# A two-stage vision tower on one core: the second attention's inner norm from the variance of the norm in front, and a new written order of the second stage

## The chip, the cores and the metric

The kernel runs on one core of a Trainium2 chip. Five engines of that core work side by side, each through its own list of instructions in order: TensorE (PE in the profile; its weight loads are PEld), VectorE (DVE), ScalarE (ACT), GpSimd (POOL) and SyncE (SP, which issues the transfers here). They wait for one another by semaphores. The metric is the device time of one execution in microseconds: the median of three runs before is 1842.06 us (1841.2 to 1843.24).

## The reference, cut to what matters

64 images of 3 x 224 x 224 are turned into 196 tokens of 64 channels each, and then pass four residual layers:

```python
h = tok(x)                                   # patches, 64 channels
h = h + attn0(_layernorm(h))                 # 8 heads, softmax over tokens
h = h + experts(_layernorm(h))               # 8 experts, two of them per token
h = h + attn1(_layernorm(h))                 # low-rank linear attention and an MLP
h = h + routed_mlp(_layernorm(h))            # the better half of the tokens

def _layernorm(x):                           # eps = 1e-5, no gain, no offset
    return (x - mean(x)) / sqrt(var(x) + eps)

def attn1(x):                                # x is already a _layernorm
    h = layernorm(x, g1, b1)                 # the same norm again, with gain and offset
    ...
    fx = attn + x
    return mlp(layernorm(fx, g2, b2)) + fx
```

So `attn1` normalises a tensor that has just been normalised. Its mean over the channels is zero, and its variance is v/(v+eps), where v is the variance that the norm in front of it has measured.

## The kernel before

Images are worked on in 32 pairs. The token matrix of a pair lies as four groups (G) of 98 tokens by 64 channels (CH, C). The program has two stages. The first (functions named `body1`) does patches and the first attention for all pairs; the second (`body2`, on GpSimd `body`) does experts, second attention, MLP and routed MLP. The state between them stays on the chip in the tile `h`.

Both stages are software pipelines with an order written out by hand. Each engine has a body that is called once per iteration i; a line `at(lag, step)` in it does `step` for pair i - lag. So the sequence of the `at` lines is the order of the engine's instructions, word for word, and the lag says which pair is meant. Within an engine nothing overtakes; between engines only semaphores order the work. A pair needs some six iterations to pass through the second stage; in its middle, each iteration does one step of every kind, on six different pairs.

The norms are named by a letter: a (first attention), m (experts), 3 (in front of the second attention), 4 (the second attention's own), 5 (its MLP), 6 (routed MLP). A norm has three parts:

- statistics on VectorE (`ln_stats`, L1470 to L1482): four `bn_stats` (L1477), one per group, then four `bn_aggr` (L1481), which leave mean and variance in `mv`;
- the factor on GpSimd (`rstd_pow`, L476 to L482): variance plus eps (L480), then the power -0.5 (L482);
- the product: for norms m and 3 on GpSimd (`norm_apply`, L496 to L506, x minus mean, then times the factor), for 4, 5 and 6 on VectorE (`ln_apply`, L1484 to L1494, four `tensor_scalar` of 98 x 128, each doing minus mean and times factor for one group, the input read twice to fill two copies of 64 channels).

Norm 3 writes `x3`. Norm 4 reads `x3` and writes `n3`; TensorE turns it (`turn_l1`), ScalarE and VectorE split it into two parts (`hi_l1`, `lo_l1`), and the keys and queries of the second attention follow (`l1_k`, `l1_q`, `k_exp`, `q_exp`, `q_norm`). Norm 5 ends in `turn_l2` on TensorE.

Other names that are used below: `weigh` (L1621) multiplies expert outputs by the gate on VectorE, `sum_experts` (L549) adds the four products on GpSimd, `moe_out` and `add_experts` bring the sum back into `h`. `gate_scores` and `gate_weights` (L1627 to L1656) choose two experts per token, with an exponential on ScalarE in between (`gate_exp`, L1274). `l3_w`, `router_bias` (L1279), `l3_wi` and `store_w_i` bring the routing weights of the routed MLP from TensorE over ScalarE and TensorE to VectorE; `rank_tokens` (L1711) ranks them. `base_mlp` (L556, L558) adds what the MLP's output is added to.

LN and POW (L46, L47) count how often the semaphores `ln_n` and `pow_n` rise per pair; the code waits by them.

Of the kernel before, what the change touches and what calls it, by code (L numbers as in the profile page):

```python
# [97 lines left out]
def vit_tower(nc, a, out):  # L98
    B = a["x"].shape[0]
    NP = B // 2  # L100
    with ExitStack() as ctx:
# [354 lines left out]
        def _(pool):  # L456
# [127 lines left out]
            def body(i, live):  # L584
# [4 lines left out]
                at(3, sum_experts, 1)  # L589
                at(3, sum_experts, 2)  # L590
                at(3, sum_experts, 3)
                at(1, rstd_pow, "m")
                at(6, base_ffn)
# [1284 lines left out]
```

## Time and profile before

| | |
|---|---|
| median of three runs | 1842.06 us |
| the profiled execution, its own time | 1840.83 us |
| its span, first to last instruction | 1839.1 us |
| busy: PE / PEld / DVE / ACT / POOL | 94% / 69% / 78% / 71% / 52% of the span |
| instructions: PE / DVE / ACT / POOL | 13900 / 4940 / 3834 / 978 |
| TensorE's granted clock, mean | 0.97 |

The span has two stages with different limits. Up to about 940 us the first stage runs, with transfers at about 100 GB/s; from there on the second stage runs almost without transfers (1 to 7 GB/s), and VectorE's busy tenths go from 7 to 9. In the last two of the 40 slices of the page TensorE's granted clock stands at 0.7 and 0.5, while the pipeline empties. The shares of the span are means over these parts, so the change, which touches only the second stage, has to be read from the second stage.

A row of the timeline tells start, duration, engine, line, operation and tiles of an instruction or of a run of equal ones; the duration of an instruction is longer than its distance to the next one, since the engines overlap the end of one instruction with the start of the next.

### The profile page before, as it was taken

How to read it: one execution, taken by the hardware profiler on the slowest of the kernel's cores; microseconds unless marked ns; L12 is line 12 of the kernel's file. 1: busy time of each engine (PE TensorE's matmuls, PEld its weight loads, DVE VectorE, ACT ScalarE, POOL GpSimd, SP SyncE). 2: the span in 40 equal slices, each digit the busy share in tenths (PEclk: the TensorE clock that was granted, in tenths of full speed). 3: DMA queues.
4: the chain of work that ended last, by engine and by line, in shares of the span. 5: the costliest groups of instructions: out<-in, count | busy, mean ns of one | idle time of the engine just before them, and what ended most of it. 6: DMA issues, size and time to landing. Idle time of an engine off the chain costs nothing.

```text
span 1839.1 us, 42512 instructions
## 1 busy us (share of the span) xinstructions
PE 1728.6 (94%) x13900; PEld 1263.7 (69%) x13900; DVE 1442.8 (78%) x4940; ACT 1307.1 (71%) x3834; POOL 965.3 (52%) x978
## 2 busy tenths in 40 slices
PE   4999899899999999999989999999999999999976
PEld 3666667667667667667655777777777777777755
DVE  4667777777777777777756899999999999999973
ACT  0677577576776776776746788888888888888852
POOL 4555254444544544544215566666666666666642
PEclk8999999999999999999989999999999999999975
DMA  8574545556556546546220000000000000000000
GB/s 118 85 127 100 101 100 110 102 99 122 110 100 122 112 98 123 110 99 124 72 55 1 1 6 6 4 6 6 6 6 4 6 6 6 6 4 6 6 6 7
DMA packets 138857, 105.16 MB, mean 57 GB/s; under 512 B 45264, under 2 KB 125968, under 8 KB 138640
## 3 DMA queue, kind: packets, MB, share of 16 engines
q1 hardware_dynamic: 132656, 100.57, 28.4%
q10 hardware_dynamic: 5984, 1.89, 0.8%
q8 instruction: 113, 1.85, 0.5%
q14 instruction: 104, 0.85, 0.2%
HBM read 70.31 MB, written 32.11 MB: 56 GB/s over the span
## 4 chain that ended last, share of the span: by engine, by line
PE 60%; DVE 24%; ACT 7%; issue 6%; SPq 1%; DMA 1%; POOL 1%; DVEq 0%; ACTq 0%; POOLq 0%
PE bank L623 42%; PE bank L747 11%; DVE st L1477 4%; PE bank L769 3%; DVE prob_t L1493 3%; DVE prob_t L1711 2%; DVE mv L1481 2%; PE bank L699 2%; ACT L1264 2%; ACT hid L1242 2%; DVE n L1493 2%; DVE ctx_sb L1360 2%; DVE prob L1621 1%; DVE x_parts L1360 1%; DVE m_bd L1703 1%
## 5 line engine op out<-in xcount | busy, mean ns | idle before, releaser
L1157 ACT ACTIVATE prob<-bank,nmax 98x196 f32<-98x196 f32 x1024 | 421.4, 434 | 62.5 <-DVE nmax L1508 60.8
L526 POOL COPY hid<-x_sb 48x1568 f32<-48x1568 f32 x128 | 392.8, 3068 | 99.3 <-DVE y_a L1493 80.9
L1508 DVE TENSOR_REDUCE nmax<-bank 98x2 f32<-98x392 f32 x512 | 264.5, 558 | 99.8 <-PE bank L623 99.8
L1242 ACT ACTIVATE hid<-bank,b_c 128x392 f32<-128x392 f32 x512 | 274.4, 583 | 72.9 <-PE bank L623 70.2
L747 PEld LDWEIGHTS bank<-ident,prob 98*98 98x98 f32 x2048 | 179.2, 128 | 80.3 <-issue 46.0
L747 PE MATMUL bank<-ident,prob 98*98 98x98 f32 x2048 | 223.2, 252 | 10.6 <-DVE prob_t L1519 10.3
L623 PE MATMUL bank<-x_a,g_sb 64*98 64x196 f32 x2048 | 217.4, 341 | 6.0 <-ACT prob L1157 2.4
L1157 ACT ACTIVATION_READ_ACCUMULATOR prob<-bank,nmax 98x1 f32 x1024 | 222.2, 217 | 0.0
L623 PEld LDWEIGHTS bank<-x_a,g_sb 64*98 64x98 f32 x2048 | 159.9, 163 | 69.7 <-issue 55.1
L1168 ACT ACTIVATE prob_t<-bank 98x392 f32<-98x392 f32 x256 | 128.9, 503 | 103.5 <-PE bank L747 103.5
L480 POOL TENSOR_TENSOR ve_a<-mv_a,eps 98x4 f32<-98x4 f32 x32 | 6.4, 199 | 362.0 <-DVE mv_a L1481 362.0
L623 PE MATMUL bank<-x_parts,w_hi 128*128 128x392 f32 x512 | 193.7, 378 | 0.4 <-ACT hid L1242 0.3
L623 PE MATMUL bank<-prob_t,v_tok 98*64 98x392 f32 x1024 | 193.4, 498 | 0.7 <-DVE ctx_sb L1360 0.7
L623 PE MATMUL bank<-hid,w_t 128*64 128x392 f32 x1024 | 182.7, 499 | 0.0
L1542 DVE COPY ctx_t<-bank 128x392 f32<-128x392 f32 x128 | 72.1, 563 | 136.4 <-PE bank L623 136.3
L623 PE MATMUL bank<-x_parts,w_lo 128*128 128x392 f32 x512 | 174.7, 341 | 0.0
L1519 DVE COPY prob_t<-bank 98x392 f32<-98x392 f32 x256 | 142.5, 557 | 4.3 <-PE bank L747 4.2
L549 POOL TENSOR_TENSOR prob<-prob 128x392 f32<-128x392 f32 x96 | 98.2, 1023 | 86.7 <-DVE prob L1621 86.7
L482 POOL TENSOR_TENSOR rstd<-ve,half 98x4 f32<-98x4 f32 x128 | 132.7, 1036 | 10.0
L623 PEld LDWEIGHTS bank<-hid,w_t 128*64 128x64 f32 x1024 | 67.6, 136 | 86.0 <-issue 74.7
L623 PEld LDWEIGHTS bank<-prob_t,v_tok 98*64 98x64 f32 x1024 | 70.6, 137 | 58.3 <-issue 49.7
L1493 DVE TENSOR_SCALAR prob_t<-ctx_sb,mv,rstd 98x128 f32<-98x128 f32 x256 | 106.9, 479 | 1.4 <-POOL rstd L482 1.2
(242 smaller groups left out, 3785.8 us busy)
## 6 DMA issues: line engine op xcount, KB each, us to landing
x_sb<-in_x_dram SPq DMA_DIRECT2D x189, 196.0 KB, 5.9
ctx_scratch<-ctx_sb SPq DMA_DIRECT2D x128, 196.0 KB
ctx_r<-ctx_scratch SPq DMA_DIRECT2D x64, 392.0 KB, 4.4
v_scratch<-v_lin SPq DMA_DIRECT2D x32, 98.0 KB, 2.1
v_tok<-v_scratch SPq DMA_DIRECT2D x64, 49.0 KB
out_dram<-ctx_sb SPq DMA_DIRECT2D x64, 49.0 KB
x_sb<-in_x_dram ACTq DMA_DIRECT2D x3, 196.0 KB, 7.4
ctx_r<-in_L_ffn_W_dram SPq DMA_DIRECT2D x2, 192.0 KB
```

What stands on the lines that cost most here:

```text
L482: nc.gpsimd.tensor_tensor(rstd[n][:, :], ve[n][:, :], half[:, :], ALU.pow).then_inc(S[f"pow_{n}"], 1)
L526: nc.gpsimd.tensor_copy(dst, src[:, :, :, HALF_PX * half:HALF_PX * (half + 1)])\
L549: nc.gpsimd.tensor_tensor(prod[:, 0, :], prod[:, 0, :], prod[:, ep, :], ALU.add).then_inc(S["prod_sum"], 1)
L623: return nc.tensor.matmul(o, l, r, start=start, stop=stop)
L747: last = nc.tensor.transpose(bank[PT_BANK[t % 2]][0:CH, q * CH:(q + 1) * CH], p[:, 4 * hh + q, tc * CH:(tc + 1) * CH], ident[0:CH, 0:CH])
L1157: last = nc.scalar.activation(prob[c][0:CH, n * TOK:(n + 1) * TOK], bank[b][0:CH, i * TOK:(i + 1) * TOK], ACT.Exp, bias=nmax[c][:, n:n + 1 ...
L1168: nc.scalar.activation(prob_t[c][0:CH, q * 4 * CH:(q + 1) * 4 * CH], bank[6][0:CH, 0:4 * CH], ACT.Copy).then_inc(S["pt_act"], 1)
L1242: nc.scalar.activation(hid[:, ep % 2, q % 4, :], bank[FF1_BANK[q % 2]][:, 0:PAIR], ACT.Relu, bias=b1_c[:, q:q + 1]).then_inc(S["relu_done" ...
L1477: last = V.bn_stats(st[n][:, g, :], src(g))
L1493: last = V.tensor_scalar(o, x, mv[n][:, g, 0:1], rstd[n][:, g:g + 1], ALU.subtract, ALU.mult)
L1508: V.tensor_reduce(nmax[c][:, n:n + 3:2], bank[slot_banks("q", j, s // 2)[k % 2]][0:CH, 0:PAIR].rearrange("p (n t) -> p n t", n=2), AX_X, A ...
L1519: V.tensor_copy(prob_t[c][0:CH, q * 4 * CH:(q + 1) * 4 * CH], bank[1][0:CH, 0:4 * CH]).then_inc(S["pt_dve"], 1)
```

## The change

Norm 4 no longer has statistics. Its factor comes from what norm 3 left: v times rstd_3 squared, plus eps, to the power -0.5, in four small GpSimd operations (`rstd_twice`) right behind the factor of norm 3. The mean is taken as zero, so the product on VectorE is one `tensor_tensor` of 98 x 512 with the factor broadcast, in place of four `tensor_scalar`. Beside this the `at` lines of all four engines of the second stage stand in a new order. The first stage is unchanged.

```diff
-LN = {"a": 3, "m": 4, "3": 3, "4": 3, "5": 3, "6": 3}
-POW = {n: 3 if n in POOL_NORMS else 2 for n in LN}
+LN = {"a": 3, "m": 4, "3": 3, "4": 1, "5": 3, "6": 3}
+POW = {"a": 2, "m": 3, "3": 3, "4": 4, "5": 2, "6": 2}
...
+            def rstd_twice(j):
+
+                rstd_pow(j, "3")
+                tt = nc.gpsimd.tensor_tensor
...
+                tt(ve["4"][:, :], mv["3"][:, :, 1], rstd["3"][:, :], ALU.mult).then_inc(S["pow_4"], 1)
...
+                tt(ve["4"][:, :], ve["4"][:, :], rstd["3"][:, :], ALU.mult).then_inc(S["pow_4"], 1)
...
+                tt(ve["4"][:, :], ve["4"][:, :], eps[:, :], ALU.add).then_inc(S["pow_4"], 1)
...
+                tt(rstd["4"][:, :], ve["4"][:, :], half[:, :], ALU.pow).then_inc(S["pow_4"], 1)
...
-                at(3, rstd_pow, "3")
...
+                at(5, base_mlp)
+                at(3, rstd_twice)
                 at(3, norm_apply, "3")
-                at(3, rstd_pow, "4")
...
-                elif n == "4":
-                    ln_stats(n, j, lambda g: x3[:, g, :], "ln_3", LN["3"] * (j + 1))
...
                 if n == "4":
-                    ln_apply(n, j, lambda g: x3[:, g, :],
-                             lambda g: n3[:, g, 0:2 * C].rearrange("p (k c) -> p k c", k=2), "l1_g", j)
+
+                    dve.wait_ge(S["pow_4"], POW["4"] * (j + 1))
+                    dve.wait_ge(S["ln_3"], LN["3"] * (j + 1))
+                    at_least(dve, S["l1_g"], j)
+                    tt(n3[:, :, 0:2 * C].rearrange("p g (k c) -> p g k c", k=2),
+                       x3[:, :, :].unsqueeze(2).to_broadcast([CH, G, 2, C]),
+                       rstd["4"][:, :].unsqueeze(2).unsqueeze(3).to_broadcast([CH, G, 2, C]),
+                       ALU.mult).then_inc(S["ln_4"], 1)
```

What stands where is shown at three places, as the built programs list it (buffer numbers kept, the waits in brackets). VectorE before, from norm 4's statistics to its product and the ranks behind it; `st_4`, `mv_4` are norm 4's statistics, `st_5`, `mv_5` norm 5's, `n3` the product of norm 4, `ctx_sb0` holds `fx`, `prob_t1` the routing ranks and, in the piece after this one, `prob_t0` norm 5's output:

```order
L1477 BN_STATS st_4<-x3 98x6 [waits ln_3]
L1477 BN_STATS st_4<-x3 98x6 x3
L1481 BN_AGGR mv_4<-st_4 98x2 [waits ln_4]
L1481 BN_AGGR mv_4<-st_4 98x2 x3
L1360 TENSOR_TENSOR ctx_sb0<-bank5,x3b 98x256 [waits l2_base,ln_5,l1_x3b,l1_attn]
L1477 BN_STATS st_5<-ctx_sb0 98x6 [waits l1_fx]
L1477 BN_STATS st_5<-ctx_sb0 98x6 x3
L1481 BN_AGGR mv_5<-st_5 98x2 [waits ln_5]
L1481 BN_AGGR mv_5<-st_5 98x2 x3
L1493 TENSOR_SCALAR n3<-x3,mv_4,rstd_4 98x128 [waits l1_g,pow_4]
L1493 TENSOR_SCALAR n3<-x3,mv_4,rstd_4 98x128 x3
L1711 SCALAR_TENSOR_TENSOR prob_t1,rank_w<-prob_t1,w_i,tie_tok 98x196 [waits l3_wis]
```

VectorE in the changed kernel, around the same place (lines are 14 further down):

```order
L1374 TENSOR_TENSOR ctx_sb0<-bank6,base2 98x256 [waits l3_base,l2_base,l2_out]
L1708 COPY w_i<-bank0 98x4 [waits l3_wi]
...
L1374 TENSOR_TENSOR ctx_sb0<-bank5,x3b 98x256 [waits l2_base,ln_5,l1_x3b,l1_attn]
L1491 BN_STATS st_5<-ctx_sb0 98x6 [waits l1_fx]
L1491 BN_STATS st_5<-ctx_sb0 98x6 x3
L1495 BN_AGGR mv_5<-st_5 98x2 [waits ln_5]
L1495 BN_AGGR mv_5<-st_5 98x2 x3
L1374 TENSOR_TENSOR n3<-x3,rstd_4 98x4x128 [waits l1_g,ln_3,pow_4]
L1725 SCALAR_TENSOR_TENSOR prob_t1,rank_w<-prob_t1,w_i,tie_tok 98x196 [waits l3_wis]
L1725 SCALAR_TENSOR_TENSOR prob_t1,rank_w<-prob_t1,w_i,tie_tok 98x196 x3
L1507 TENSOR_SCALAR prob_t0<-ctx_sb0,mv_5,rstd_5 98x128 [waits l2_xt,pow_5]
```

Eight statistics instructions are gone, four products have become one, and the copy of `w_i`, which stood behind norm 3's statistics, now stands behind the add that makes `h4` (here `ctx_sb0<-bank6,base2`).

GpSimd before, from norm 3's factor to `base_mlp`, behind which norm m's product follows; `base2` is `base_mlp`'s, `x3` norm 3's product, `centred` norm m's:

```order
L480 TENSOR_TENSOR ve_3<-mv_3,eps 98x4 [waits pow_3,ln_3]
L482 TENSOR_TENSOR rstd_3<-ve_3,half 98x4 [waits pow_3]
L496 TENSOR_TENSOR x3<-h,mv_3 98x256 [waits ln_4,l1_x3b,pow_3]
L500 TENSOR_TENSOR x3<-x3,rstd_3 98x256 [waits pow_3]
L480 TENSOR_TENSOR ve_4<-mv_4,eps 98x4 [waits pow_4,ln_4]
L482 TENSOR_TENSOR rstd_4<-ve_4,half 98x4 [waits pow_4]
L480 TENSOR_TENSOR ve_5<-mv_5,eps 98x4 [waits pow_5,ln_5]
L482 TENSOR_TENSOR rstd_5<-ve_5,half 98x4 [waits pow_5]
L480 TENSOR_TENSOR ve_6<-mv_6,eps 98x4 [waits pow_6,ln_6]
L482 TENSOR_TENSOR rstd_6<-ve_6,half 98x4 [waits pow_6]
L556 TENSOR_TENSOR base2<-h,ctx_sb0 98x256 [waits l2_h4,l1_fx]
L558 TENSOR_TENSOR base2<-base2,mb2_b 98x256 [waits l2_base]
```

GpSimd in the changed kernel, the same stretch:

```order
L571 TENSOR_TENSOR base2<-h,ctx_sb0 98x256 [waits l2_h4,l1_fx]
L573 TENSOR_TENSOR base2<-base2,mb2_b 98x256 [waits l2_base]
L480 TENSOR_TENSOR ve_3<-mv_3,eps 98x4 [waits pow_3,ln_3]
L482 TENSOR_TENSOR rstd_3<-ve_3,half 98x4 [waits pow_3]
L491 TENSOR_TENSOR ve_4<-mv_3,rstd_3 98x4 [waits pow_4,ln_4,pow_3]
L493 TENSOR_TENSOR ve_4<-ve_4,rstd_3 98x4 [waits pow_4]
L495 TENSOR_TENSOR ve_4<-ve_4,eps 98x4 [waits pow_4]
L497 TENSOR_TENSOR rstd_4<-ve_4,half 98x4 [waits pow_4]
L511 TENSOR_TENSOR x3<-h,mv_3 98x256 [waits ln_4,l1_x3b,pow_3]
L515 TENSOR_TENSOR x3<-x3,rstd_3 98x256 [waits pow_3]
L511 TENSOR_TENSOR centred<-h,mv_m 98x256 [waits ln_m,pow_m]
L521 TENSOR_TENSOR prob_t0<-centred,rstd_m 98x4x64 [waits xm_t,pow_m]
```

The two wide adds of `base_mlp` have moved from behind the factors of norms 5 and 6 to in front of norm 3's factor; the factor of norm 4 is made before `x3`; norm m's three wide steps now stand in front of norm 5's factor.

ScalarE before, around the gate's exponential; `prob_t1` is `router_bias`, `ctx_r00` the MLP's `l2_gelu`, `hid` are the `relu` steps:

```order
L1286 ACTIVATE ctx_r00<-bank6,m1_bias 128x392 [waits l2_ff]
L1279 ACTIVATE prob_t1<-bank0,br_b 98x392 [waits l3_rank,l3_w]
L1286 ACTIVATE ctx_r00<-bank6,m1_bias 128x392 [waits l2_ff]
L1242 ACTIVATE hid<-bank1,b1_c 128x392 [waits ff2_ready,ff1_ready]
L1242 ACTIVATE hid<-bank7,b1_c 128x392 [waits ff1_ready]
L1274 ACT_TABLE_LOAD
L1274 ACTIVATE gexp<-gexp 98x32 [waits gate_link]
L1242 ACTIVATE hid<-bank1,b1_c 128x392 [waits ff1_ready]
L1242 ACTIVATE hid<-bank7,b1_c 128x392 [waits ff1_ready]
```

ScalarE in the changed kernel, the same stretch:

```order
L1300 ACTIVATE ctx_r00<-bank6,m1_bias 128x392 [waits l2_ff]
L1256 ACTIVATE hid<-bank1,b1_c 128x392 [waits ff2_ready,ff1_ready]
L1256 ACTIVATE hid<-bank7,b1_c 128x392 [waits ff1_ready]
L1300 ACTIVATE ctx_r00<-bank6,m1_bias 128x392 [waits l2_ff]
L1288 ACT_TABLE_LOAD
L1288 ACTIVATE gexp<-gexp 98x32 [waits gate_link]
L1256 ACTIVATE hid<-bank1,b1_c 128x392 [waits ff1_ready]
L1256 ACTIVATE hid<-bank7,b1_c 128x392 [waits ff1_ready]
L1293 ACTIVATE prob_t1<-bank0,br_b 98x392 [waits l3_rank,l3_w]
L1256 ACTIVATE hid<-bank1,b1_c 128x392 [waits ff2_ready,ff1_ready]
```

`router_bias` has moved from between the two `l2_gelu` to behind the exponential and two more `relu`; the second `l2_gelu`, which waits for TensorE, now stands right in front of the exponential. On TensorE the matmuls that feed it (`l2_in` for the second half) and `l3_w` have moved from in front of `ff1` 0 to behind `moe_out`.

## Rows read from the trace of the kernel before

**Rows 1.** Ten pairs: stretch, length; busy us of PE, PEld, DVE, ACT, POOL

```profile
1300.00:1557.10 257.10, 246.21 (x1872) 192.93 (x1870) 242.00 (x1021) 213.59 (x411) 165.32 (x240) 1.00 0.03 5
```

**Rows 2.** Timeline, VectorE: start us, us, engine; first `gate_scores` step, pairs 5 and 32

```profile
1045.43 0.19 DVE L1360 TENSOR_TENSOR gs<-bank,bg_b 98x32 f32<-98x32 f32 x1
...
1739.99 0.19 DVE L1360 TENSOR_TENSOR gs<-bank,bg_b 98x32 f32<-98x32 f32 x1
```

**Rows 3.** Waits of the same ten pairs: us in total, times, longest us

```profile
PE bank L699 <- DVE prob_t L1493: 8.9, 10, 0.9
PE bank L623 <- DVE x_parts L1360: 2.0, 10, 0.2
DVE qmax L1685 <- ACT ql L1270: 2.5, 10, 0.2
```

**Rows 4.** Timeline, VectorE, one pair, around norm 4

```profile
1333.67 0.41 DVE L1360 TENSOR_TENSOR ctx_sb<-bank,base 98x256 f32<-98x256 f32 x1
1334.00 0.34 DVE L1694 COPY q_t<-bank 64x196 f32<-64x196 f32 x1
...
1336.23 0.61 DVE L1477 BATCH_NORM_STATS2 st<-x 98x6 f32<-98x64 f32 x4
...
1337.28 0.42 DVE L1360 TENSOR_TENSOR ctx_sb<-bank,x3b 98x256 f32<-98x256 f32 x1
...
1338.68 1.09 DVE L1493 TENSOR_SCALAR n<-x,mv,rstd 98x128 f32<-98x128 f32 x4
1339.69 0.42 DVE L1711 SCALAR_TENSOR_TENSOR prob_t<-prob_t,w_i,tie_tok 98x196 f32<-98x196 f32 x1
```

**Rows 5.** By line, ten pairs, VectorE: ns minimum/median/maximum

```profile
L1493 DVE TENSOR_SCALAR prob_t<-ctx_sb,mv,rstd x80: 335/341/882, 1315.3 to 1551.4; 98x128 f32<-98x128 f32 x80
L1493 DVE TENSOR_SCALAR n<-x,mv,rstd x40: 319/342/344, 1313.0 to 1545.1; 98x128 f32<-98x128 f32 x40
...
L1360 DVE TENSOR_TENSOR above<-above,tie_exp x10: 424/424/426, 1303.8 to 1535.2; 98x256 f32<-98x256 f32 x10
L1360 DVE TENSOR_TENSOR comb<-gexp,gmax x10: 191/192/195, 1307.0 to 1538.4; 98x32 f32<-98x32 f32 x10
L1360 DVE TENSOR_TENSOR comb<-comb x10: 604/608/610, 1307.4 to 1538.8; 98x32 f32<-98x32 f32 x10
```

**Rows 6.** Groups by line, ten pairs, VectorE: busy us, mean ns

```profile
L1493 DVE TENSOR_SCALAR prob_t<-ctx_sb,mv,rstd 98x128 f32<-98x128 f32 x80 | 32.9, 473 | 0.0
```

**Rows 7.** Timeline, GpSimd, the same pair: norm 3, then `base_mlp`

```profile
1331.70 0.20 POOL L480 TENSOR_TENSOR ve<-mv,eps 98x4 f32<-98x4 f32 x1 [0.67 <-DVE mv L1481]
1331.98 1.02 POOL L482 TENSOR_TENSOR rstd<-ve,half 98x4 f32<-98x4 f32 x1
1333.08 0.61 POOL L496 TENSOR_TENSOR x<-h,mv 98x256 f32<-98x256 f32 x1
1333.77 0.61 POOL L500 TENSOR_TENSOR x<-x,rstd 98x256 f32<-98x256 f32 x1
...
1341.63 0.73 POOL L556 TENSOR_TENSOR base<-h,ctx_sb 98x256 f32<-98x256 f32 x1
```

**Rows 8.** Timeline, VectorE: the four products of norm 5

```profile
1341.06 2.19 DVE L1493 TENSOR_SCALAR prob_t<-ctx_sb,mv,rstd 98x128 f32<-98x128 f32 x4
```

**Rows 9.** Chain that ended last, after pair 32: start us, us, what

```profile
1748.06 0.61 DVE st L1477 x4
```

**Rows 10.** Timeline, the gate's exponential: TensorE (`moe_out`), ScalarE, VectorE

```profile
1329.08 0.91 PE L623 MATMUL bank<-ident,prob 128*98 128x64 f32 x8
...
1328.65 0.58 ACT L1286 ACTIVATE ctx_r<-bank,m_bias 128x392 f32<-128x392 f32 x1
...
1330.20 1.28 ACT L1274 ACT_TABLE_LOAD   x1
1331.49 0.23 ACT L1274 ACTIVATE gexp<-gexp 98x32 f32<-98x32 f32 x1
...
1332.03 0.19 DVE L1645 SCALAR_TENSOR_TENSOR gexp<-rank_e,gexp 98x32 f32<-98x32 f32 x1
```

More of the change, by code:

```diff
@@ L171, in vit_tower @@
         NORMS = "am3456"
-        st = {n: sb(f"st_{n}", [CH, G, 6]) for n in NORMS}
-        mv = {n: sb(f"mv_{n}", [CH, G, 2]) for n in NORMS}
+        st = {n: sb(f"st_{n}", [CH, G, 6]) for n in "am356"}
+        mv = {n: sb(f"mv_{n}", [CH, G, 2]) for n in "am356"}
         ve = {n: sb(f"ve_{n}", [CH, G]) for n in NORMS}
@@ L587, in at @@
                         step(i - lag, *args)
[L589 to L593, printed above, removed]
-                at(3, rstd_pow, "3")
+                at(5, base_mlp)
+                at(3, rstd_twice)
                 at(3, norm_apply, "3")
-                at(3, rstd_pow, "4")
+                at(1, norm_apply, "m")
                 at(4, rstd_pow, "5")
                 at(5, rstd_pow, "6")
-                at(4, base_mlp)
-                at(1, norm_apply, "m")
+                at(3, base_attn)
+                at(2, sum_experts, 1)
                 at(6, route)
                 at(6, finish_pair)
-                at(3, base_attn)
+                at(5, base_ffn)
+                at(2, sum_experts, 2)
+                at(2, sum_experts, 3)
+                at(0, rstd_pow, "m")
             run_lagged(pool, NP, DEPTH, body)
@@ L1088, in body2 @@
                 at(3, l1_kt)
+                at(4, l2_in, 0)
                 at(1, gate_mm)
-                at(5, l3_w)
-                at(4, l2_in, 1)
+                at(3, l1_g)
                 at(1, ff1, 0)
@@ L1095, in body2 @@
                 at(2, moe_out)
-                at(3, l1_g)
-                at(5, l3_wi)
-                at(4, l2_out)
+                at(4, l2_in, 1)
+                at(5, l3_w)
                 at(1, ff1, 1)
                 at(3, l1_qm)
+                at(4, l2_out)
                 at(1, ff1, 2)
+                at(5, l3_wi)
                 at(1, turn_gate)
@@ L1124, in body2 @@
                 at(2, l1_k)
-                at(1, spread_gate, 3)
                 at(1, ff1, 6)
+                at(0, turn_xm)
+                if i == 0:
+                    body1(NP + DEPTH1 - 2, lambda lag: lag >= DEPTH1 - 1)
+                    pe.wait_ge(S["pt_dve"], 8 * NP)
+                    pe.wait_ge(S["pt_act"], 8 * NP)
+                    pe.wait_ge(S["ctx_norm"], 4 * NP)
                 at(2, l1_q)
+                at(5, l3_out)
+                at(1, ff1, 7)
             pe.wait_ge(S["exp_done"], 16 * NP)
@@ L1324, in body2 @@
                     body1(NP + DEPTH1 - 2, lambda lag: lag >= DEPTH1 - 1)
+                at(4, hi_l3)
                 at(3, l2_gelu, 0)
-                at(4, router_bias)
-                at(3, l2_gelu, 1)
                 at(0, relu, 0)
                 at(0, relu, 1)
+                at(3, l2_gelu, 1)
                 at(0, gate_exp)
@@ L1332, in body2 @@
                 at(0, relu, 3)
+                at(4, router_bias)
                 at(0, relu, 4)
@@ L1803, in at @@
                         step(i - lag, *args)
+                at(3, lo_l1)
+                at(5, norm_apply, "6")
+                at(2, weigh, 0)
+                at(2, weigh, 1)
+                at(6, select_tokens)
                 at(3, k_max)
                 at(3, q_shift)
-                at(6, select_tokens)
                 at(6, add_b2)
+                at(0, norm_stats, "m")
                 at(4, lo_l2)
-                at(0, norm_stats, "m")
                 at(3, q_norm)
@@ L1817, in body2 @@
                 at(3, k_norm)
+                at(5, lo_l3)
                 at(1, gate_scores)
```

35 lines of the change are left out of this document (13 added, 22 removed).

## The prediction

> **What bounds the kernel now.** The change touches only the second stage, so I cut that stage out first. The first `gate_scores` step starts at 1045.43 us for pair 5 and at 1739.99 us for pair 32 [rows 2]: 27 pairs in 694.56 us, 25.72 us a pair. Then the busy times of ten pairs [rows 1], a tenth of each: TensorE 24.62, VectorE 24.20, ScalarE 21.36, GpSimd 16.53 us of 25.71. Two engines are nearly full, and the waits say which of them is behind. TensorE's 1.09 idle us a pair are two waits for VectorE: 0.89 for norm 5's product and 0.20 for a split part. VectorE has one wait that counts, 0.25 us a pair for ScalarE's `q_exp` [rows 3]; the rest of its 1.5 us lies in gaps of some hundredths between instructions that wait for one another. So VectorE sets the period of 25.72 us, and TensorE is 1.1 us behind it. What VectorE loses, the period loses, until TensorE is full.
>
> **The change part by part.**
>
> *Statistics of norm 4.* VectorE goes from 1336.23 to 1337.28 through them [rows 4]: 1.05 us a pair, removed. Behind them the queue moves up whole.
>
> *The product.* The four `tensor_scalar` go from 1338.68 to 1339.69 [rows 4]: 1.01 us. The one `tensor_tensor` of 512 elements is not in the trace. With two operands in SBUF, 32 elements take 192 ns and 256 take 424 ns [rows 5], 1.04 ns per element; 256 more than that make 690 ns. The next instruction starts about 80 ns before such a one ends (1333.67 + 0.41 against 1334.00 [rows 4]), so it holds the queue for 0.61 us. Lower end 0.42 us (the 256-element row as it stands), upper end 1.22 us, when it starts behind a wide GpSimd step of 0.61 us [rows 7]. I take 0.61: saved 0.40 us.
>
> The Trainium skill has a rule that speaks against this swap. VectorE: DVE Perf Modes, section on the TRN2 errata, gives an SBUF-to-SBUF step 58 cycles plus one per element, halved for an fp32 `tensor_scalar` but not for `tensor_tensor`: as an estimate from that page, 4 x 127 ns before and 594 ns after, a loss of 0.09 us. The four products here stand 0.25 us apart, twice that estimate, so I stay with the rows; by the page VectorE would end 0.49 us a pair higher than below.
>
> *GpSimd's hold.* VectorE's steps on SBUF tiles are longer while GpSimd runs a wide step. The eight products of norms 5 and 6 have a median of 341 ns, a maximum of 882 [rows 5] and a mean of 473 [rows 6]; norm 5's four take 2.19 us [rows 8], with `base_mlp`'s first add starting at 1341.63 [rows 7] in their midst. That is 8 x 0.132 = 1.06 us a pair. A step of 32 elements takes 608 instead of 192 ns [rows 5], just when norm 3's product runs: 0.42 us. The tiny steps of the factors seem not to hold: norm 4's four products, which stand among them, never took more than 344 ns [rows 5]. The new order takes `base_mlp` away from norm 5's product and puts four tiny steps between norm 3's factor and its product, so both overlaps should go. What remains of other overlaps I don't count. Against that the wide product now comes near norm m's three wide steps. Ends: 0 and 1.48 us; I take 1.0.
>
> VectorE's need becomes 25.72 - 1.05 - 0.40 - 1.0 = 23.3 us a pair.
>
> *GpSimd's chain.* Norm 4's factor gains two small steps, 0.28 us each as `ve` to power shows (1331.70 to 1331.98), and the whole chain from norm 3's statistics to a finished `x3` is 0.28 + 1.10 + 3 x 0.28 + 1.10 + 0.69 + 0.61 = 4.62 us, by the distances and the last duration in [rows 7]. VectorE before needed 6.98 us from there (1331.70) to `n3` (1338.68); without the statistics and the 0.42 of hold it needs 5.5. So `x3` and the factor are 0.9 us early, and the added steps cost nothing; with that cover gone each late microsecond is one of VectorE's. In front of the chain stands `base_mlp` now, about 1.5 us, with nothing to wait for but tiles of the iteration before.
>
> *TensorE.* Nothing is added or removed. Its wait for norm 5's product (0.89) goes, since VectorE is there 0.4 + 1.0 us sooner after the `fx` statistics, and then TensorE is full: 24.62 us as counted. It is the next bound, above VectorE's 23.3.
>
> *ScalarE and the gate.* The second `l2_gelu` (0.58 us) stood ahead of `moe_out`; in the new order its matmuls stand behind it. `moe_out` ends at 1329.99; two matmuls (I take 0.5), gelu, table load 1.28 and the exponential 0.23 behind that end at about 1332.6, and VectorE wants the result at 1332.03 [rows 10]. That is a new wait of up to 0.6 us on VectorE, where there was 0.31 us to spare. I take it whole; with it VectorE stands at 23.9, still under TensorE, so it costs little as long as the hold does go.
>
> *The sum.* I put the new period at 24.7 us: TensorE's 24.62, and 0.1 for waits that don't hide. 27 pairs x 1.02 = 27.5 us. Pairs 1 to 4, where the pipeline fills, I give 2. After pair 32 the chain that ended last still runs on VectorE through norm 4's statistics and product [rows 9], twice, and TensorE cannot be the bound there: 2 x 1.45 = 2.9. Together 32.4. From the profiled execution, 1840.83 us (span 1839.1 and 1.7 around it), that gives 1808.4; the median of the runs is 1.2 us longer, so the forecast is 1810 us, minus 1.7%.
>
> **The rivals.**
>
> *B, TensorE is not the bound.* The busy time of matmuls counts ends that are modelled, and weight loads fill only 19.29 us a pair [rows 1]. Then VectorE's need with the new wait sets the period, 24.0 us: 27 x 1.72 + 4.9 = 51, 1791 us. For it: waits of TensorE under about 0.2 us are hidden inside the modelled durations. Against it: the two waits above already add up to all of the idle time that TensorE shows. The Trainium skill, Perfetto Trace Analysis, Identifying the Most-Contended Engine, says this in general: matmul busy time is a bad measure of headroom, the busy share of weight loads a good one. By that rule TensorE stands at 75% here and would not bind; no row here tells which.
>
> *C, the cover is used up.* GpSimd's hold does not go but moves (VectorE 24.26), the product waits 0.6 us behind norm m's steps, and the gate's wait of 0.6 comes on top: 25.46. 27 x 0.26 + 4 = 11, 1831 us. For it: norm m's three wide steps now stand directly behind `x3`, when `n3` is due. Against: `n3` is due 0.9 us after `x3`, and centring and the first of the two products are over in about 1.4.
>
> *D, slower.* GpSimd works in order. If the last `sum_experts`, norm m's factor and `base_mlp` are still ahead of it when norm 3's statistics are ready, 1.0 + 1.4 + 1.5 us stand in front of a chain of 4.62, VectorE waits for `n3` some 3.0 us, and 23.3 + 3.0 = 26.3: 27 x 0.58 = 16 us lost, 3 gained in the end, 1855 us. It decides from 2.4 us of lateness on (25.72 - 23.3). Against it: GpSimd is idle for 9 us a pair and in the old order waited for these statistics for 0.67 us [rows 7].
>
> *E, no change.* The wait moves: TensorE is coupled to VectorE and ScalarE at almost every step, and the slack of 1.1 us is eaten by ScalarE's chain behind `l1_k`. Period 25.6 to 25.7, 1840 us.
>
> **How the numbers follow.** Forecast 0.48, B 0.17, C 0.20, D 0.07, E 0.08. The likeliest time is 1810 us; its own range, periods of 24.4 to 25.0, is 1802 to 1818. The range for 8 in 10 runs from B's 1791, rounded down, to C's 1831 and a little beyond: 1790 to 1835. What a measurement of this kernel can tell from no change is about 0.2%, 3.7 us. Faster by more: forecast, B and C, 0.85; within: E, 0.08; slower: D, 0.07.
>
> **What the profile after would show.** The distance of the `gate_scores` steps over 27 pairs should be 24.7 us. VectorE's wide product about 0.69 us if nothing holds it, 1.2 or more if norm m's steps do. The products of norms 5 and 6 with a mean near 341 ns if the hold is gone, near 470 if not. TensorE's wait for norm 5's product gone from the list of waits, and TensorE busy over 98% in mid-stage; if it is 95% again with a shorter period, B was right. VectorE waiting for `gexp` of ScalarE up to 0.6 us a pair. GpSimd's wait in front of norm 3's factor tells of D: if there is none and VectorE waits at `n3`, D has come. The forecast is wrong if the period is above 25.3, or if VectorE shows more than 1.5 us a pair of waits for ScalarE or GpSimd.

## The result and the profile after

The changed kernel takes 1789.36 us (median of four runs, 1788.51 to 1791.84) beside 1842.63 us (four runs, 1841.2 to 1843.24) for the kernel before on the same chip: ratio 0.9714, 95% interval 0.9697 to 0.9731. It is faster by 53 us where 32 were forecast, and 0.64 us below the range's lower end. The profiled executions, 1840.83 and 1790.11 us, differ by 50.7 us, and so do their spans (1839.1 and 1788.4); the readings below account for those.

The first `gate_scores` step for pairs 5 and 32 again, from the timeline of VectorE after:

```profile
1042.92 0.19 DVE L1374 TENSOR_TENSOR gs<-bank,bg_b 98x32 f32<-98x32 f32 x1
...
1694.07 0.19 DVE L1374 TENSOR_TENSOR gs<-bank,bg_b 98x32 f32<-98x32 f32 x1
```

27 pairs in 651.15 us are 24.12 us a pair, 1.61 less than before [rows 2]. So 43.4 us come from these 27 pairs, 2.5 from the pairs up to the fifth, and 4.8 from what follows pair 32 (1788.4 - 1694.07 = 94.3 us, before 99.1).

The busy time of ten pairs after (stretch, length, then PE, PEld, DVE, ACT and POOL with their counts, granted clock, DMA share, GB/s):

```profile
1300.00:1541.20 241.20, 241.20 (x1872) 196.60 (x1872) 210.20 (x911) 213.43 (x411) 171.64 (x260) 1.00 0.03 6
```

TensorE has no gap left. A tenth of each: 24.12 for TensorE, 21.02 for VectorE, before 24.62 and 24.20 [rows 1]. TensorE's work is the same 1872 matmuls, and its busy time has still fallen by 0.50 us a pair. The waits of VectorE in that stretch (us in total, times, longest); for TensorE the view lists none:

```profile
DVE gexp L1659 <- ACT gexp L1288: 8.7, 10, 0.9
DVE x_parts L1374 <- ACT x_parts L1160: 5.1, 10, 0.5
DVE ctx_sb L1374 <- PE bank L637: 3.5, 10, 0.4
DVE m_bd L1717 <- PE bank L1012: 2.9, 10, 0.3
```

It is VectorE that waits now, 2.0 us a pair, where before TensorE waited for VectorE [rows 3]. In the chain of work that ended last, TensorE's share of the span is 91% after, 60% before; the page's line of after:

```profile
PE 91%; DVE 4%; issue 1%; ACT 1%; POOL 1%; DMA 1%; SPq 1%; POOLq 0%; DVEq 0%; ACTq 0%
```

VectorE around norm 4's product, one pair after:

```profile
1340.85 0.42 DVE L1374 TENSOR_TENSOR ctx_sb<-bank,x3b 98x256 f32<-98x256 f32 x1
1341.30 0.60 DVE L1491 BATCH_NORM_STATS2 st<-ctx_sb 98x6 f32<-98x64 f32 x4
1341.94 0.38 DVE L1495 BATCH_NORM_AGGREGATE mv<-st 98x2 f32<-98x6 f32 x4
1342.24 0.66 DVE L1374 TENSOR_TENSOR n<-x,rstd 98x512 f32<-98x512 f32 x1
1342.82 0.41 DVE L1725 SCALAR_TENSOR_TENSOR prob_t<-prob_t,w_i,tie_tok 98x196 f32<-98x196 f32 x1
...
1344.19 1.11 DVE L1507 TENSOR_SCALAR prob_t<-ctx_sb,mv,rstd 98x128 f32<-98x128 f32 x4
```

The wide product holds the queue for 0.58 us (1342.24 to 1342.82), the four before took 1.01 [rows 4]. GpSimd in the same pair, from `base_mlp`'s second add on:

```profile
1334.41 0.74 POOL L573 TENSOR_TENSOR base<-base,mb_b 98x256 f32<-98x256 f32 x1
1335.28 0.20 POOL L480 TENSOR_TENSOR ve<-mv,eps 98x4 f32<-98x4 f32 x1
...
1337.49 1.05 POOL L497 TENSOR_TENSOR rstd<-ve,half 98x4 f32<-98x4 f32 x1
...
1339.21 0.61 POOL L515 TENSOR_TENSOR x<-x,rstd 98x256 f32<-98x256 f32 x1
1339.78 0.62 POOL L511 TENSOR_TENSOR centred<-h,mv_m 98x256 f32<-98x256 f32 x1
1340.48 1.19 POOL L521 TENSOR_TENSOR prob_t<-centred,rstd_m 98x256 f32<-98x256 f32 x2
...
1344.40 1.01 POOL L482 TENSOR_TENSOR rstd<-ve,half 98x4 f32<-98x4 f32 x1
```

The chain behind norm 3's statistics takes 4.54 us (1335.28 to 1339.82) and is done 2.4 us ahead of the wide product; norm m's three wide steps are over at 1341.67, before the product starts. Beside norm 5's products only the power of a factor runs. By line, VectorE, ten pairs after (ns minimum/median/maximum):

```profile
L1507 DVE TENSOR_SCALAR prob_t<-ctx_sb,mv,rstd x80: 336/340/347, 1320.1 to 1540.2; 98x128 f32<-98x128 f32 x80
...
L1374 DVE TENSOR_TENSOR comb<-comb x10: 191/194/195, 1313.4 to 1530.4; 98x32 f32<-98x32 f32 x10
...
L1374 DVE TENSOR_TENSOR n<-x,rstd x10: 657/658/662, 1318.1 to 1535.2; 98x512 f32<-98x512 f32 x10
```

The hold is gone from these steps: the maximum of norms 5 and 6 is 347 ns (before 882, mean 473 [rows 5, 6]), `comb<-comb` is at 194 ns (before 608). The gate's exponential, ScalarE after:

```profile
1334.12 0.59 ACT L1300 ACTIVATE ctx_r<-bank,m_bias 128x392 f32<-128x392 f32 x1 [0.36 <-PE bank L637]
1334.72 1.28 ACT L1288 ACT_TABLE_LOAD   x1
1336.02 0.23 ACT L1288 ACTIVATE gexp<-gexp 98x32 f32<-98x32 f32 x1
```

It ends at 1336.25, and VectorE, which in [rows 10] came after it, now waits 0.87 us a pair for it.

### The profile page after: what moved, and what is told of

It reads as the page before. It is cut to its first block, busy times and chain, and to the rows that moved or that the text cites. A ratio compares the mean times of both kernels' runs of the same rounds, so it can differ in the third digit from the quotient of the medians.

```text
span 1788.4 us, 42223 instructions
## 1 busy us (share of the span) xinstructions
PE 1714.1 (96%) x13900; PEld 1274.6 (71%) x13900; DVE 1342.6 (75%) x4588; ACT 1305.7 (73%) x3834; POOL 984.9 (55%) x1042
## 4 chain that ended last, share of the span: by engine, by line
PE 91%; DVE 4%; issue 1%; ACT 1%; POOL 1%; DMA 1%; SPq 1%; POOLq 0%; DVEq 0%; ACTq 0%
PE bank L637 70%; PE bank L761 11%; PE bank L783 4%; PE bank L713 3%; PE bank L1048 1%; SPq L385 1%; PE bank L925 1%; PE bank L981 0%; DMA ctx_r<-in_L_ffn_W_dram 0%; PE bank L705 0%; PE bank L805 0%; PE bank L999 0%; DVE bdq L1441 0%; ACT prob L1171 0%; DVE prob_t L1507 0%
## 5 line engine op out<-in xcount | busy, mean ns | idle before, releaser
L482 POOL TENSOR_TENSOR rstd<-ve,half 98x4 f32<-98x4 f32 x96 | 98.8, 1030 | 7.5
L637 PEld LDWEIGHTS bank<-x_parts,w_hi 128*128 128x128 f32 x512 | 97.7, 191 | 3.9 <-ACT hid L1256 2.6
```

Source lines behind the costliest of these rows:

```text
L482: nc.gpsimd.tensor_tensor(rstd[n][:, :], ve[n][:, :], half[:, :], ALU.pow).then_inc(S[f"pow_{n}"], 1)
L637: return nc.tensor.matmul(o, l, r, start=start, stop=stop)
```

## The experiments

Two questions were open. What bounds the changed kernel: theory T says TensorE, whose real need is 24.12 us or less; the rival says VectorE's loop. And what of the change pays: the algebra, the order as a whole, or one thing in it, GpSimd's hold. Periods are read like the one above; busy times are per pair, from windows of ten pairs. The runs stand beside runs of the kernel before on the same chip, 1836 to 1843 us by chip, so their ratios compare better than their medians.

| run | us, median | ratio to before, 95% interval | period | PE busy | DVE busy |
|---|---|---|---|---|---|
| changed kernel | 1789.36 | 0.9714 [0.9697, 0.9731] | 24.12 | 24.12 | 21.02 |
| e1_stats_back | 1798.81 | 0.9794 [0.9774, 0.9815] | 24.26 | 24.26 | 21.84 |
| e4_less_tensor | 1777.74 | 0.9673 [0.965, 0.9696] | 23.69 | 23.69 | 20.94 |
| e8_gate_early | 1790.53 | 0.9736 [0.9713, 0.976] | 24.10 | 24.10 | 21.03 |
| e6_tensor_order | 1793.69 | 0.9755 [0.9731, 0.9778] | 24.26 | 24.20 | 21.06 |
| e2_algebra_only | 1823.06 | 0.992 [0.9902, 0.9938] | 25.09 | 24.70 | 22.27 |
| e3_order_only | 1840.31 | 1.0017 [1.0005, 1.0029] | 25.72 | 24.57 | 23.57 |
| e5_base_moved | 1827.87 | 0.9942 [0.9924, 0.9959] | 25.28 | 24.68 | 23.71 |
| e9_algebra_base | 1803.9 | 0.9799 [0.9783, 0.9814] | 24.46 | 24.27 | 21.58 |
| e7_base_back | 1802.29 | 0.9801 [0.9774, 0.9829] | 24.41 | 24.24 | 21.63 |
| e10_order_dve_pool | 1859.03 | 1.0094 [1.0079, 1.0109] | 26.21 | 24.67 | 21.08 |
| e11_order_pe_act | 2014.52 | 1.0944 [1.0926, 1.0963] | 31.69 | 28.14 | 22.42 |

### What bounds the changed kernel

**e1_stats_back.** The changed kernel with norm 4's eight statistics instructions back on VectorE; nothing reads what they leave.

```diff
-LN = {"a": 3, "m": 4, "3": 3, "4": 1, "5": 3, "6": 3}
+LN = {"a": 3, "m": 4, "3": 3, "4": 3, "5": 3, "6": 3}
...
                 at(4, norm_stats, "6")
+                at(2, norm_stats, "4")
```

> The changed kernel, with norm 4's eight statistics instructions put back on VectorE at their old place (the result is not used). Theory T (TensorE sets the period of 24.12 us, VectorE has room): VectorE gets 1.05 us more a pair, and it waited about 2 us a pair (gate exponential 0.87, split part 0.51, add 0.35, m_bd 0.29), so the period stays at 24.1 to 24.3 and the time at 1789 to 1797 us. Theory R (VectorE still sets the period, with the gate's wait in it): 27 x 1.05 = 28 us more, about 1818 us.

Ten pairs:

```profile
1300.00:1542.60 242.60, 242.60 (x1874) 196.59 (x1872) 218.44 (x992) 214.29 (x411) 171.92 (x260) 1.00 0.03 6
```

0.82 us a pair more on VectorE cost 0.14 us a pair: VectorE has slack, as T has it. The time, 1798.8, lies just above T's range. Pair 5's `gate_scores` starts at 1047.4 instead of 1042.9, and what follows pair 32 is 1.9 us longer. Of the 4.5 us ahead of pair 5, 3.6 lie between the first steps of pairs 1 and 2: there TensorE's granted clock was 0.50 from 960 to 965 us and 0.72 from 965 to 970, where the changed kernel had 0.97 and 1.00, so it ran longer at 1.2 instead of 2.4 GHz. That the statistics cause this is not shown; e3, which has them too, has 1.00 in both stretches.

**e4_less_tensor.** The changed kernel without the low half of the weights in the first products of the two MLPs, four matmuls a pair.

```diff
-                mm2(bank[b][:, 0:PAIR], hi[:, k * 128:(k + 1) * 128], lo[:, k * 128:(k + 1) * 128],
-                    x[:, :]).then_inc(S[ready], 1)
+                mm(bank[b][:, 0:PAIR], hi[:, k * 128:(k + 1) * 128], x[:, :]).then_inc(S[ready], 1)
```

> The changed kernel without the low half of the weights in the first products of the two MLPs (that part of the sum is left out): four matmuls a pair less, each 0.18 us from start to start, 0.71 us. Theory T (TensorE sets the period): 24.12 - 0.71 = 23.4 us a pair unless ScalarE or VectorE come in at once, 1770 us. Theory R (VectorE or a chain of waits sets it): unchanged, 1787 to 1790 us.

```profile
1300.00:1536.90 236.90, 236.90 (x1832) 190.74 (x1830) 209.43 (x911) 212.30 (x411) 171.24 (x261) 1.00 0.03 6
```

40 matmuls fewer in ten pairs, period 0.43 us shorter: less work on TensorE shortens the period, so TensorE binds. It gave 0.43 and not the 0.71 that was expected, with no gap in the row. From start to start the turns of `prob_t` now take 0.16 us a pair longer, and the step in front of the `k_t` matmuls 0.09: TensorE begins to wait again, under its counted time, so the next bound is near.

**e8_gate_early.** The second `l2_in` on TensorE ahead of `ff1` 0 and the second `l2_gelu` on ScalarE ahead of the first two `relu`, so that the gate's exponential is early again.

```diff
+                at(4, l2_in, 1)
                 at(1, ff1, 0)
...
                 at(2, moe_out)
-                at(4, l2_in, 1)
...
                 at(3, l2_gelu, 0)
+                at(3, l2_gelu, 1)
                 at(0, relu, 0)
                 at(0, relu, 1)
-                at(3, l2_gelu, 1)
```

> The changed kernel with the second l2_gelu taken out of the gate's way: on TensorE its matmuls stand in front of ff1 0, on ScalarE it stands in front of relu 0. Theory T: VectorE's wait for the gate's exponential goes from 0.87 to about 0.3 us a pair, and the period stays at 24.1, since TensorE sets it; 1787 to 1791 us. Theory G (that wait is part of what sets the period): 0.5 us a pair less, 23.6, 1775 us.

The 0.87 us of wait for the exponential are gone from VectorE's list, which still adds up to 2.0 us a pair (0.47 of it now in front of `store_w_i`, 0.33 at `h`), and the period is 24.10. The new wait cost nothing: it lay under TensorE.

**e6_tensor_order.** TensorE alone: `l1_g` behind `ff1` 0, `turn_l1` ahead of `spread_gate` 2; on ScalarE `hi_l1` ahead of `store_gate` 2.

```diff
-                at(3, l1_g)
                 at(1, ff1, 0)
...
+                at(3, l1_g)
...
-                at(1, spread_gate, 2)
                 at(2, turn_l1)
+                at(1, spread_gate, 2)
...
-                at(0, store_gate, 2)
                 at(1, hi_l1)
+                at(0, store_gate, 2)
```

> The changed kernel with two steps moved on TensorE, so that plain fp32 matmuls stand together: l1_g behind ff1 0 (in front of moe_out), turn_l1 in front of the third spread_gate (and on ScalarE hi_l1 in front of the third store_gate). In the changed kernel the first split matmul behind a plain one takes 0.26 to 0.28 us to the next, others 0.18. Theory T (TensorE's start-to-start time is the period): two such places less, 0.18 us a pair, 23.94 us, 5 us less in all, ratio to the changed kernel 0.997. Theory N (another chain is as long as TensorE's): 24.1 us or more, no gain.

No gain, 24.26 us, as theory N has it: a miss for theory T's idea that these two places on TensorE cost the period time in the changed order. TensorE now shows 0.06 us a pair of idle time; which chain holds it is not shown.

### What of the change pays

**e2_algebra_only** and **e3_order_only.** The two halves: the new algebra in the order of before, and the order of after with norm 4 computed as before.

```diff
-                at(3, rstd_pow, "3")
+                at(3, rstd_twice)
                 at(3, norm_apply, "3")
-                at(3, rstd_pow, "4")
...
-                at(2, norm_stats, "4")
```

(These are the `at` lines of e2, whose order is otherwise the old one. e3 keeps the three removed lines in the new order, with the statistics behind those of norm 6.)

> The order of before, with the new way to norm 4's factor and the one wide product. Theory T: VectorE sets the period there, 25.72 - 1.05 - 0.36 = 24.3 us with all of GpSimd's hold left, TensorE's need of 24.12 just below it; 24.3 to 24.5 us a pair, 1842 - 27 x 1.3 - 5 = about 1802 us. Theory C (the busy time of TensorE as counted before, 24.62, is its need): 1808 us or more. Theory O (only the order matters): within 5 us of 1842.

> The new order with norm 4 as it was before (own statistics, factor behind norm 3's product on GpSimd, four products). Theory T: without GpSimd's hold VectorE needs 25.72 - 1.9 = 23.8 us and TensorE 24.12, but norm 4's longer chain comes through GpSimd late, behind norm 3's product: 24.2 to 24.9 us a pair, 1797 to 1815 us. Theory A (only the work taken from VectorE matters): above 1830 us.

Alone the halves give 0.64 and 0.00 us a pair, together 1.61. The periods that theory T gave for either were missed; that the order alone leaves the time over 1830 us (A) came true. e2's 1823 us lies where C put it, but its period of 25.09 is not C's 24.62 either. Groups by line of VectorE, ten pairs (busy us, mean ns), e2 first:

```profile
L1507 DVE TENSOR_SCALAR prob_t<-ctx_sb,mv,rstd 98x128 f32<-98x128 f32 x80 | 28.8, 422 | 0.0
L1374 DVE TENSOR_TENSOR ql<-ql,qmax 98x128 f32<-98x128 f32 x20 | 13.7, 684 | 0.7
```

and e3:

```profile
L1493 DVE TENSOR_SCALAR prob_t<-ctx_sb,mv,rstd 98x128 f32<-98x128 f32 x80 | 22.3, 342 | 0.3
L1493 DVE TENSOR_SCALAR n<-x,mv,rstd 98x128 f32<-98x128 f32 x40 | 21.3, 591 | 0.0
L1360 DVE TENSOR_TENSOR ql<-ql,qmax 98x128 f32<-98x128 f32 x20 | 5.8, 292 | 0.7
```

In the old order the hold stays (products 422, and `ql<-ql,qmax` at 684, 292 in e3). In the new order it moves from norms 5 and 6 onto norm 4's four products, 591 instead of 342 ns, since these now stand beside norm m's wide steps. VectorE is still busy 0.63 us a pair less than before, but its new wait for the gate's exponential, 0.86 us, uses that up. TensorE in e3 waits in turn for both products:

```profile
PE bank L699 <- DVE prob_t L1493: 6.0, 10, 0.6
PE bank L699 <- DVE n L1493: 5.5, 10, 0.6
```

**e5_base_moved** and **e9_algebra_base.** One `at` line of the new order, `base_mlp` ahead of norm 3's factor, in the otherwise old order of all engines: e5 with the old algebra, e9 with the new.

```diff
+                at(5, base_mlp)
                 at(3, rstd_pow, "3")
...
-                at(4, base_mlp)
```

> The kernel before with one step moved: base_mlp on GpSimd stands in front of norm 3's factor, as in the changed order, nothing else. Theory H (GpSimd's wide steps hold VectorE's products, and VectorE sets the period before): the products of norms 5 and 6 go from 473 to about 345 ns, VectorE loses 1.06 us a pair, period 24.7 us, 27 x 1.06 = 28 us less. Theory P (the products are long for another reason): 473 ns as before, 1842 us. Theory W (the hold goes, but a chain of waits as in the run with the new algebra alone takes its place): products near 345 ns and a period of 25 or more.

> The new algebra in the old order of all engines, and of the order one step alone: base_mlp stands in front of norm 3's factor on GpSimd, as in the run where the old algebra had it there. Theory A (the two gains add): the algebra alone took 0.64 us off the period of 25.72 and the moved step 0.45, together 24.6 us a pair, about 1806 us, ratio 0.981. Theory J (they pay more together, since with both VectorE's loop falls below TensorE's need): 24.1 to 24.3 us, 1790 to 1798 us. Theory M (the hold only moves on, to norm m's centring and product, which then stand beside the products of norms 5 and 6): 24.9 us or more, over 1813 us, with products of norms 5 and 6 at a mean of 420 ns or more.

VectorE of e5, then of e9:

```profile
L1493 DVE TENSOR_SCALAR prob_t<-ctx_sb,mv,rstd 98x128 f32<-98x128 f32 x80 | 28.0, 416 | 0.0
L1360 DVE TENSOR_TENSOR comb<-comb 98x32 f32<-98x32 f32 x10 | 1.9, 192 | 0.3
```

```profile
L1507 DVE TENSOR_SCALAR prob_t<-ctx_sb,mv,rstd 98x128 f32<-98x128 f32 x80 | 22.2, 339 | 0.0
L1374 DVE TENSOR_TENSOR ql<-ql,qmax 98x128 f32<-98x128 f32 x20 | 10.1, 505 | 0.7
```

In e5 `base_mlp` no longer stands beside the products, but norm m's centring and product do, so the hold falls only from 473 to 416 ns; `comb<-comb` is free of it (608 to 192), while `gexp<-rank_e,gexp` ahead of it goes from 194 to 516. Together VectorE is busy 0.49 us a pair less, and the period is 0.45 shorter, 25.28: neither H's free products nor P's unchanged ones were met, W's period of 25 or more was, but with the hold still there. In e9, with VectorE's statistics out of the way, the products stand beside nothing wide: 339 ns, no hold, period 24.46, between the theory that the gains add (24.6) and the one that they pay more together (24.3). So the algebra and one line moved bring 1.27 of the 1.61 us a pair, without the rest of the order.

**e7_base_back.** The reverse: the changed kernel with `base_mlp` behind norm 6's factor.

```diff
-                at(5, base_mlp)
...
                 at(5, rstd_pow, "6")
+                at(4, base_mlp)
```

> The changed kernel with base_mlp on GpSimd behind norm 6's factor again, where it stood before. Theory H: the hold comes back on the products of norm 5 or 6 (a mean of 420 to 480 ns instead of 341), about 1 us a pair on VectorE, which waits 2 us a pair here; as TensorE sets the period it costs little: 24.1 to 24.5 us a pair, ratio to the changed kernel 1.000 to 1.008. Theory L (VectorE's chain from the gate's exponential to norm 5's product, some 23.5 us around, is nearly as long as TensorE's need): 24.5 us, 1.006 or more.

```profile
L1507 DVE TENSOR_SCALAR prob_t<-ctx_sb,mv,rstd 98x128 f32<-98x128 f32 x80 | 29.1, 425 | 0.3
```

The hold is back (425 ns, 8 x 0.084 = 0.67 us a pair), the period 0.29 us longer: less than half of it shows, since VectorE has slack. The period, 24.41, lies inside H's 24.1 to 24.5; the ratios, 0.9801 to 0.9714, make it 1.009 of the changed kernel, above H's 1.008 and where L has it. So this run does not tell H from L.

**e10_order_dve_pool** and **e11_order_pe_act.** The changed kernel with the old order on TensorE and ScalarE, and with the old order on GpSimd and VectorE.

Of e10, TensorE:

```diff
+                at(6, l3_out)
+                at(1, turn_xm)
...
-                at(3, l1_g)
+                at(5, l3_w)
+                at(4, l2_in, 1)
                 at(1, ff1, 0)
...
                 at(2, moe_out)
-                at(4, l2_in, 1)
-                at(5, l3_w)
+                at(3, l1_g)
+                at(5, l3_wi)
```

Of e11, VectorE:

```diff
+                at(5, store_w_i)
                 at(1, gate_weights)
...
+                at(4, add_h4)
                 at(3, store_qm)
-                at(4, add_h4)
-                at(5, store_w_i)
```

> The changed kernel with the old order on TensorE and ScalarE, so the new order on GpSimd and VectorE alone. Theory H (the order pays because wide GpSimd steps no longer stand beside VectorE's steps): products of norms 5 and 6 at a mean of 341 to 360 ns, period 24.1 to 24.5 us, 1790 to 1802 us, ratio 0.971 to 0.979. Theory S (the order of TensorE and ScalarE carries the gain, or the four orders only fit together): period 25.0 us or more, 1815 us or more.

> The changed kernel with the old order on GpSimd and VectorE (without norm 4's statistics), so the new order on TensorE and ScalarE alone. Theory H: the hold stays, products of norms 5 and 6 at a mean near 420 ns, period near 25.1 us as with the algebra alone, 1823 us, ratio near 0.992. Theory S: 24.1 to 24.5 us, 1790 to 1802 us.

Both are slower than the kernel before. e10 has no hold (341 ns on average), so the order of GpSimd and VectorE alone does remove it, and still the period is 26.21, as theory S has it: ScalarE and VectorE now wait for TensorE's steps in their old places, and TensorE waits 1.4 us a pair for VectorE's `x_parts`. The longest waits of ScalarE and VectorE:

```profile
ACT prob_t L1293 <- PE bank L637: 25.1, 10, 2.5
...
DVE h L1374 <- PE bank L637: 9.7, 10, 1.0
DVE prob L1635 <- PE bank L637: 9.3, 10, 0.9
```

In e11 VectorE stands before `store_w_i` for TensorE's later `l3_wi`, and TensorE before `turn_gate` for what VectorE does behind it:

```profile
DVE w_i L1708 <- PE bank L1048: 37.3, 10, 5.1
...
PE bank L925 <- DVE comb L1374: 22.3, 10, 2.3
```

TensorE's granted clock averaged 0.88 in those ten pairs, against 1.00 in the other kernels', so some of that stretch was at 1.2 instead of 2.4 GHz. In one place TensorE was busy for 1.13 of 3.17 us (1338.04 to 1341.21), and the next 3.17 us had a granted clock of 0.50. Neither theory gave e11's 31.69 (H 25.1, S 24.1 to 24.5). The two runs show that these two mixtures leave engines waiting for steps in their old places; that no other mixture would do is not shown, and e9 comes close with one line.

## Why the prediction was right and wrong

**The step that failed** is TensorE: "and then TensorE is full: 24.62 us as counted". TensorE does become the next bound, but without a gap it takes 24.12 us. The counted busy time held about half a microsecond of waits a pair. In the timeline of before one can see it where [rows 3] puts the wait of 0.9 us for norm 5's product (start, duration):

```profile
1342.15 0.34 PE L623 MATMUL bank<-x_parts,f_lo 128*128 128x392 f32 x1
1343.39 0.53 PE L699 MATMUL bank<-ident,prob_t 98*128 98x98 f32 x4 [0.91 <-DVE prob_t L1493]
1343.90 0.42 PE L623 MATMUL bank<-x_parts,wqk_hi 128*96 128x392 f32 x1
```

after:

```profile
1346.14 0.34 PE L637 MATMUL bank<-x_parts,f_lo 128*128 128x392 f32 x1
1346.32 0.50 PE L713 MATMUL bank<-ident,prob_t 98*128 98x98 f32 x4
1346.60 0.40 PE L637 MATMUL bank<-x_parts,wqk_hi 128*96 128x392 f32 x1
```

and in e9, whose TensorE has the order of before, step for step:

```profile
1354.01 0.34 PE L637 MATMUL bank<-x_parts,f_lo 128*128 128x392 f32 x1
1354.19 0.50 PE L713 MATMUL bank<-ident,prob_t 98*128 98x98 f32 x4
1354.49 0.42 PE L637 MATMUL bank<-x_parts,wqk_hi 128*96 128x392 f32 x1
```

From the first start to the third 1.75 us before, 0.46 after and 0.48 in e9: 1.29 has gone, where the view of waits showed 0.91. The matmul `f_lo` lasts 0.34 us, but the next one can start 0.18 after it; a wait that fits into the other 0.16 appears in no view and counts as busy time. The same holds behind the last of the four turns.

A rival is that the new order of the matmuls shortened TensorE's work. It explains little. Within the old order counted busy time runs from 24.27 us a pair (e9) to 24.70 (e2), within the new one from 24.12 (after) to 24.57 (e3). As an estimate, the shortest distance to the next start at each of the 187 places of a pair, among the kernels with the same order (medians of 18 pairs), adds up to 23.9 us for the old order (before, e2, e5, e9, e10) and to 23.8 for the new one (after, e1, e3, e7); taking the shortest of several, it leans a little low. So the two orders ask nearly the same of TensorE; of the 1.8 us by which the period before exceeds that sum, the view of waits showed 1.09. Means by line would mislead here: `f_hi` goes from 382 to 342 ns and `m_hi` from 382 to 436 because their neighbours changed; in e9 they are at 383 and 384.

The 27 pairs gave 43.4 us instead of 27.5; that is 15.9 of the 18.3 us by which the gain between the profiles (50.7) exceeds the sum (32.4). 1.9 are the end (4.8 for 2.9), and 0.5 the filling.

**Which engine bounds**: right. Before, VectorE: e5 takes 0.49 us of its busy time and 0.45 off the period. e2 and e9 take more from it (1.93 and 2.62 us) than the period gives (0.64 and 1.27), since VectorE then waits 1.7 and 1.9 us a pair, mostly for TensorE and ScalarE. After, TensorE, by e1, e4 and e8, with another bound close behind it (e4, e7). The signs that the prediction named for being wrong (a period above 25.3, more than 1.5 us of waits for ScalarE or GpSimd) did not come, 24.12 and 1.38; neither stood for a faster kernel, and the range ended at B's time, rounded down.

**Statistics and product**: the statistics' 1.05 is gone; e1, which brings them back, has 0.82 us more busy time on VectorE. The product saves 0.43 for 0.40 forecast; it takes 658 ns for an estimated 690. By the estimate from the Trainium skill's VectorE: DVE Perf Modes, the section on the TRN2 errata, it would have taken 594 ns, each of the four removed products 127, and the swap would have lost 0.09 us; the section itself says that its row comes out too low. The rows here agree with that: 658 ns, and 0.25 us from one removed product to the next.

**The hold**: the mechanism is shown by e5, e9, e3 and e7: the products, `comb<-comb` and `ql<-ql,qmax` are long where a wide GpSimd step runs beside them, and moving either one moves the hold. The starts and durations say more than the prediction had. In before, e2, e3, e5 and e7 (from 1300 to 1541 us) 72 products of norms 4, 5 and 6 started inside a wide step; all ended at least 0.08 us after it, 63 of them within 0.09. Those that started 0.14 us or more ahead of it kept their 0.34. Not every step on SBUF tiles is held: in the changed kernel 46 of the 80 `bn_stats` on `ctx_sb` lie inside a wide step, at a mean of 215 ns against 210. The size was taken too low: 1.0 against the 1.06 + 0.41 (`comb<-comb`) that went, and `ql<-ql,qmax` fell from 504 to 292 ns, twice a pair, 0.42 us that the prediction left out among the overlaps it did not count. Its row of before, ten pairs (busy us, mean ns):

```profile
L1360 DVE TENSOR_TENSOR ql<-ql,qmax 98x128 f32<-98x128 f32 x20 | 10.1, 504 | 0.7
```

VectorE's need, period less its listed waits, went from 25.47 to 22.1 us, where 23.3 was forecast; the statistics, the product and these three (1.05 + 0.43 + 1.06 + 0.41 + 0.42) add up to that. TensorE being the bound, that error cost the forecast little.

**GpSimd's chain**: 4.54 us for 4.62, and it costs nothing; it has 2.4 us of cover, not 0.9, since VectorE with its new waits takes 6.96 us from there to `n3` (1335.28 to 1342.24), not 5.5. Rival D has not come: GpSimd no longer waits in front of norm 3's factor (1335.28), as D would have it, but VectorE has no wait at `n3`.

**The gate's wait**: came where it was named, 0.87 us for "up to 0.6", and costs nothing (e8).

**Rivals.** B's time, 1791 us, is near by luck, its reason is wrong: it has TensorE idle again and VectorE setting the period, and the windows and e4 show the reverse. Its argument for itself, that short waits hide inside modelled durations, is what happened. The Trainium skill's Perfetto Trace Analysis, Identifying the Most-Contended Engine, warns against matmul busy time as a measure of headroom; that warning the 0.50 us bear out. The busy share of weight loads, one of the two measures that it names instead, does not tell here: it is 82% of the stretch (196.60 of 241.20) where TensorE binds, and was 75% where it did not. C: the hold did not move, the wide product starts 0.57 us after norm m's steps end; e3 shows what C would have looked like. E is refuted by the period.

**What stays open**: which of the remaining order brings e9's 24.46 to 24.12. `ql<-ql,qmax` is one candidate (505 and 292 ns), not tested alone. Another is what TensorE waits for in e9: start to start it loses 0.26 us behind the turns of `kl`, where `wg_hi` waits for VectorE's `x_parts`, and 0.14 in front of `moe_out`. Mixing orders by engine (e10, e11) could not tell, since it made new waits.

## What to carry to other kernels

A matmul engine's counted busy time is an upper bound of its need: before taking it as the next floor, compare the start-to-start distance of the same two matmuls where the second waits and where it does not, and let the range reach down to the sum of the short ones. Look at what runs on GpSimd beside each slow VectorE step, and move one line; here one line and the cheaper norm brought four fifths of the steady gain. Halves of such a change need not add up: the new order alone measured zero, since the hold moved on and a new wait opened, and still it is part of the gain.

## What the runs showed of the hardware

- Small GpSimd steps did not hold VectorE: the power on 98 x 4, about 1.0 us long, ran beside 40 of the 80 products of norms 5 and 6 in the changed kernel (in the pair shown from 1344.40 on), and none took more than 347 ns. Steps of 98 x 256 did: means of 416 to 473 ns in e5, e2, e7 and before, single ones to 882. A held product ended 0.08 to 0.09 us after the wide step.
- A 98 x 512 fp32 `tensor_tensor` from SBUF took 657 to 662 ns on VectorE and let the next instruction start after 0.58 us.
- The duration of a matmul in the trace is not that of the work alone: `m_hi` and `f_hi`, equal in shape, have means of 436 and 342 ns in the changed kernel and 382 both before, with other matmuls in front of them.
- A matmul of 0.34 us let the next one start 0.18 us after it, so a wait of up to 0.16 us left no gap in TensorE's busy time.
